# Vision tower layer: another order of the woven streams, and four neighbouring tokens on each partition

### Which function is being tuned?

```python
def _attn(q, k, v, scale):                      # tokenizer: four of these, D = 8
    w = jax.nn.softmax(jnp.einsum('bld,bmd->blm', q, k) / scale, axis=-1)
    return jnp.einsum('blm,bmd->bld', w, v)
ecg_out = qkv_ecg_inter + alpha * qkv_ecg_intra # pcg_out likewise, then concatenated to 128
...
h = jnp.concatenate([cls, h], axis=1)
logits = jnp.einsum('bhid,bhjd->bhij', q + rel_content_bias, k)
h = h + jnp.einsum('bhij,bhjd->bhid', jax.nn.sigmoid(logits), v)   # on layernorm(h)
...
vals, idx = jax.lax.top_k(softmax(xf @ Wr + br), 2)
y = relu(xf @ W1e + b1e) @ W2e + b2e            # expert e of 8, added with its weight
```

### What does the change do?

The lengths and spans of the weaving get other numbers, and the experts' shares of two batches lose a tile each. Token 4p+t of a batch now stands at partition p, place t (before: token 128t+p); the input, its columns in token order as before, is read through a strided view, and the token numbers, the loads of Z and the stores of the output follow. VectorE's reciprocals wait once for each bank, for its last max step, instead of for all sixteen steps.

```diff
@@ -90,7 +90,9 @@
     c[:, R_TILE:R_TILE + NFULL] = np.arange(NFULL)
     for k in range(2):
         at = R_ID + k * (B * LT + 1)
-        c[:, at:at + B * LT + 1] = 2 * (P * np.arange(B * LT + 1)[None, :] + p[:, None]) + k
+        t = np.arange(B * LT)[None, :]
+        c[:, at:at + B * LT] = 2 * (L * (t // LT) + LT * p[:, None] + t % LT) + k
+        c[:, at + B * LT] = 2 * (L * B + p) + k
     c[:, R_NOWHERE] = NOWHERE
     return c
 
@@ -129,16 +131,16 @@
 SCHED = parse("scha schb schc schd")
 CLASS = parse("cls0 clp0 cls1 cls2 clp2 cls3 clp3 cls4 cls5 clp5 cls6")
 LENGTH = {'k': 2.5, 'q': 2.0, 'v': 3.6, 'max': 0.56, 'neg': 2.5, 'shift': 5.5, 'rcp': 1.0, 'exp': 1.8, 'av': 1.2, 'ot': 0.0,
-          'norm': 3.0, 'ln1': 5.0, 'xT': 3.0, 'xp': 3.0, 'tk': 1.01, 'tq': 1.0, 'qp': 0.7, 'kp': 1.0, 'tanh': 2.54, 'use':
-          3.3, 'at': 0.0, 'mix': 1.55, 'mid': 3.0, 'lnb': 4.0, 'yT': 2.55, 'logits': 4.0, 'topa': 2.5, 'topb': 2.5, 'topc':
-          5.0, 'topd': 2.17, 'rank': 2.0, 'pos': 1.5, 'scha': 1.5, 'schb': 1.5, 'schc': 1.5, 'schd': 1.5, 'cls': 3.0, 'clp':
-          1.0, 'setup': 1.0, 'ft': 2.69, 'fu': 2.0, 'fy': 4.2}
-LONG = {('v', 1): 3.0, ('max', 15): 4.0, ('av', 0): 0.04, ('av', 2): 0.0, ('av', 4): 0.0, ('av', 6): 0.0, ('av', 7): 3.0,
+          'norm': 3.0, 'ln1': 5.0, 'xT': 3.0, 'xp': 3.0, 'tk': 1.01, 'tq': 0.85, 'qp': 0.7, 'kp': 0.9, 'tanh': 2.54, 'use':
+          3.3, 'at': 0.0, 'mix': 1.12, 'mid': 3.6, 'lnb': 3.8, 'yT': 2.55, 'logits': 4.96, 'topa': 2.5, 'topb': 1.95,
+          'topc': 2.91, 'topd': 1.28, 'rank': 2.0, 'pos': 1.8, 'scha': 1.5, 'schb': 1.5, 'schc': 2.1, 'schd': 1.5, 'cls':
+          3.0, 'clp': 1.0, 'setup': 0.3, 'ft': 2.69, 'fu': 2.0, 'fy': 4.2}
+LONG = {('v', 1): 3.0, ('max', 15): 4.0, ('av', 0): 0.0, ('av', 2): 0.06, ('av', 4): 0.0, ('av', 6): 0.0, ('av', 7): 3.0,
         ('tanh', 2): 0.0, ('tanh', 4): 0.0, ('tanh', 8): 0.0, ('tanh', 10): 0.14, ('tanh', 12): 0.0, ('tanh', 14): 0.0,
-        ('kp', 1): 4.0, ('v', 2): 4.32, ('exp', 5): 2.7}
-SPANS = {'proj': (-0.036, 0.492), 'heads': (0.205, 1.03), 'tokens': (0.03, 0.972), 'route': (1.06, 1.674), 'experts':
-         (0.052, 1.001), 'class': (-0.84, -0.1), 'last route': (0.127, 0.361), 'last gap': (-0.024, 0.517)}
-SHARE = [0, 6, 12, 18, 24, 36]
+        ('kp', 1): 4.0, ('exp', 5): 2.7, ('tanh', 7): 4.0, ('qp', 7): 2.98, ('v', 5): 2.4, ('qp', 3): 0.8}
+SPANS = {'proj': (-0.036, 0.492), 'heads': (0.205, 1.03), 'tokens': (0.024, 0.972), 'route': (1.06, 1.674), 'experts':
+         (0.052, 1.001), 'class': (-0.861, -0.077), 'last route': (0.059, 0.362), 'last gap': (0.046, 0.524)}
+SHARE = [0, 6, 11, 17, 24, 36]
 
 
 def experts(first, end):
@@ -270,6 +272,10 @@
 
 
 W_SLOT, W_READY, W_READ, W_BEFORE = places()
+
+
+def last_of(steps):
+    return {W_SLOT[s]: s for s in steps}.values()
 
 
 def slot(s, j=0):
@@ -355,6 +361,7 @@
         AC = ctx.enter_context(nc.psum_tensor("AC", [P, L], F32))
         Y = ctx.enter_context(nc.psum_tensor("Y", [P, L], F32))
 
+        xv = xin[:].rearrange("d (p t) -> d t p", t=LT)
         zc, oc = ot[0:B, 0, 0:2 * D].rearrange("p (s d) -> p s d", s=2), AT[0:B, 0, 0:D]
         ident = con[:, C_ID:C_ID + P]
         ones = con[:, C_ONES:C_ONES + P]
@@ -510,7 +517,7 @@
                         for k in range(RBUF):
                             sp.wait_ge(sc_done[k], 16 * ((NT - 1 - k) // RBUF + 1))
                     if i < B:
-                        src = Z[2 * L * i:2 * L * (i + 1), :].rearrange("(t p s) d -> p t s d", p=P, s=2)
+                        src = Z[2 * L * i:2 * L * (i + 1), :].rearrange("(p t s) d -> p t s d", p=P, s=2)
                         sp.dma_start(zb[:, i, :, :, :], src).then_inc(z_in[i], 16)
                     else:
                         sp.dma_start(zc, Z[2 * L * B:2 * TOK, :].rearrange("(b s) d -> b s d", s=2)).then_inc(z_in[i], 16)
@@ -701,7 +708,7 @@
                 elif kind == "sum":
                     act.wait_ge(sum_ready, i + 1)
                     if i < B:
-                        dst = A["out"][i, 1:L + 1, :].rearrange("(t p) d -> p t d", p=P)
+                        dst = A["out"][i, 1:L + 1, :].rearrange("(p t) d -> p t d", p=P)
                         act.dma_start(dst, te[:, i % OUTS, :].rearrange("p (t d) -> p t d", d=D)).then_inc(out_done[i % OUTS], 16)
                     else:
                         act.dma_start(A["out"][:, 0, :], oc).then_inc(out_done[i % OUTS], 16)
@@ -942,8 +949,8 @@
                     wait(dve, shift_rows, n + 1)
                     v.tensor_tensor(qs[:], qs[:], kk[:], ALU.add).then_inc(w_read[slot(s)], 1)
                 elif kind == "rcp":
-                    for k in range(LT * ATT):
-                        wait_read(dve, ("max", k, n))
+                    for k in last_of([("max", k, n) for k in range(LT * ATT)]):
+                        wait_read(dve, k)
                     link(v.reciprocal(den[:], den[:]))
                     link(v.tensor_tensor(den[:, :, :, 0], den[:, :, :, 0], ag[:].unsqueeze(1).to_broadcast([P, LT, 2]),
                                          ALU.mult))
@@ -1145,14 +1152,14 @@
                     if n == 0:
                         pe.wait_ge(first_in, 16 * len(FIRST))
                     wait(pe, xin_ready, 16 * (n + 1))
-                    mm(w, wqk[:, P:2 * P], xin[:], start=True, stop=True).then_inc(w_ready, 1)
+                    mm(w, wqk[:, P:2 * P], xv, start=True, stop=True).then_inc(w_ready, 1)
                 elif kind == "q":
                     if n == 0:
                         pe.wait_ge(wq_ready, 1)
-                    mm(w, wqk[:, 0:P], xin[:], start=True, stop=True).then_inc(w_ready, 1)
+                    mm(w, wqk[:, 0:P], xv, start=True, stop=True).then_inc(w_ready, 1)
                 elif kind == "v":
                     for k in range(2):
-                        ins = mm(w[:, k * ATT * C:(k + 1) * ATT * C], xin[:, tile(2 * i + k)], wv[:], start=True, stop=True)
+                        ins = mm(w[:, k * ATT * C:(k + 1) * ATT * C], xv[:, 2 * i + k, :], wv[:], start=True, stop=True)
                     ins.then_inc(w_ready, 1)
                 elif kind == "max":
                     t, at = divmod(i, ATT)
```

### What did one profiled run look like?

How to read it: one execution, slowest core, us unless ns; L and a number is a source line. 1 busy time by engine, 2 the same in 40 slices (tenths; PEclk the granted TensorE clock), 3 DMA queues, 4 the chain that set the end, 5 groups by cost and what they waited for, 6 DMA issues and landing times.

```text
span 791.9 us, 12758 instructions
## 1 busy us (share of the span) xinstructions
PE 675.0 (85%) x3950; PEld 425.5 (54%) x3950; DVE 391.6 (49%) x1251; ACT 446.9 (56%) x907; POOL 202.3 (26%) x234
## 2 busy tenths in 40 slices
PE   5885798799899889998999899989999998768850
PEld 3644444543554356456645664556457657768750
DVE  3616614752655376437634763476345643533225
ACT  1542875686386558655865586568655554324420
POOL 4002001204303120423042304230422353353330
PEclk8577999799969999999999999999999999889995
DMA  8500000000000701321132113211323457836848
GB/s 233 118 0 1 13 1 1 14 1 28 14 1 21 212 16 38 94 81 51 38 98 78 51 37 98 80 35 37 98 83 105 118 165 251 327 96 198 270 147 290
DMA packets 41905, 72.03 MB, mean 91 GB/s; under 512 B 7092, under 2 KB 27102, under 8 KB 41840
## 3 DMA queue, kind: packets, MB, share of 16 engines
q1 hardware_dynamic: 33184, 60.65, 25.4%
q0 software_dynamic: 4416, 8.48, 3.1%
q10 hardware_dynamic: 4240, 2.10, 0.9%
HBM read 60.03 MB, written 16.42 MB: 97 GB/s over the span
## 4 chain that ended last, share of the span: by engine, by line
PE 56%; issue 15%; DVE 11%; ACT 8%; POOL 4%; DMA 4%; SPq 1%; POOLq 0%; DVEq 0%; ACTq 0%
PE W L1203 10%; PE W L1268 8%; PE W L1263 7%; PE AC L1215 7%; PE Y L1225 5%; ACT W L636 4%; PE W L1174 3%; PE W L1162 3%; POOL Xs L565 2%; ACT te L643 2%; PE W L1130 2%; PE W L1131 1%; PE W L1132 1%; DVE qk L998 1%; PE W L1244 1%
## 5 line engine op out<-in xcount | busy, mean ns | idle before, releaser
L643 ACT ACTIVATE te<-W 128x1024 f32<-128x1024 f32 x128 | 131.9, 1033 | 58.3 <-PE W L1203 58.2
L1203 PE MATMUL W<-qk 64*128 64x512 f32 x768 | 126.2, 435 | 16.8 <-ACT W L636 11.5
L608 POOL DMA_INDIRECT Z<-ys,fr x72 | 72.7, 1010 | 229.5 <-DVE ys L1060 215.3
L698 ACT ACTIVATE hs<-W,fw 128x128 f32<-128x128 f32 x260 | 74.4, 373 | 73.2 <-PE W L1263 72.7
L636 ACT ACTIVATE W<-W,nm 128x512 f32<-128x512 f32 x128 | 85.4, 679 | 30.3 <-DVE nm L933 29.9
L1203 PEld LDWEIGHTS W<-qk 64*128 64x128 f32 x768 | 64.9, 189 | 58.4 <-issue 28.1
L933 DVE TENSOR_REDUCE nm<-W 128x1 f32<-128x512 f32 x128 | 80.5, 681 | 22.0 <-PE W L1162 21.9
L565 POOL DMA_INDIRECT Xs<-rows,posu x64 | 61.9, 967 | 109.8 <-DVE posu L773 92.8
L1263 PE MATMUL W<-fx,fw 128*128 128x128 f32 x520 | 74.4, 288 | 14.2 <-issue 9.6
L1263 PEld LDWEIGHTS W<-fx,fw 128*128 128x128 f32 x520 | 66.1, 197 | 33.4 <-issue 29.2
L631 ACT ACTIVATE xe<-W 128x1024 f32<-128x1024 f32 x64 | 64.3, 1028 | 30.8 <-PE W L1174 30.5
(11 more groups left out here) (238 smaller groups left out, 962.1 us busy)
## 6 DMA issues: line engine op xcount, KB each, us to landing
fw<-fwd SPq DMA_DIRECT2D x65, 578.0 KB, 4.2
fr<-Xs SPq DMA_DIRECT2D x72, 65.0 KB, 2.5
fwd<-in_w SPq DMA_DIRECT2D x2, 2048.0 KB, 14.9
qk<-Z SPq DMA_DIRECT2D x8, 512.0 KB, 8.9
qk<-fwd SPq DMA_DIRECT2D x7, 578.0 KB, 8.4
xin<-in_xT SPq DMA_DIRECT2D x8, 256.0 KB, 2.7
out<-te ACTq DMA_DIRECT2D x8, 256.0 KB, 5.0
Z<-ys,fr POOLq DMA_INDIRECT x72, 3.8
```

Of the source, the lines that this page charges most:

```text
L643: a.activation(te[:, at:at + 2, :], W[:, slot(s):slot(s) + 2, :], ACT.Tanh, scale=0.5 * float(DK) ** -0.5).then_inc(w_read[slot(s)], 1)
L698: ins = a.activation(hs[:, i % 2, f, :], W[:, slot(s), tile(f)], ACT.Relu, bias=weights_of(i)[:, FW_B1 + f:FW_B1 + f + 1])
L1203: ins = mm(W[:, slot(s, r), :], kp[head, j, tile(t)], qp[head, j, :], start=part == 0, stop=part == 2)
```

### What were the times without the change?

| what | value |
|---|---|
| median time of three runs | 789.7 us |
| profiled execution, its time | 793.75 us |
| its span | 791.9 us |
| mean granted clock of TensorE | 0.921 |
| TensorE (PE) busy | 675.0 us, 85% |
| ScalarE (ACT) busy | 446.9 us, 56% |
| VectorE (DVE) busy | 391.6 us, 49% |
| GpSimd (POOL) busy | 202.3 us, 26% |
| start of the load of Z | 768.80 us |

### What did the forecast say?

The prediction took TensorE to bound the steady stretch (busy 74.91 of 80 us) and summed 789.7 - 3 (weave) + 1 (strided reads) - 5 (tail) = 782.7, rounded to 783 us, range 771 to 794.

### Faster or slower?

The edit hardly moved the run time (+0.49%).

| | before | after |
|---|---|---|
| median time | 791.12 us (787.64 to 795.92, 18 runs) | 795.66 us (789.03 to 798.09, 18 runs) |
| ratio to before, 95% interval | 1 | 1.0049 [1.0026, 1.0071] |
| profiled execution, its time | 793.75 us | 789.03 us |
| its span | 791.9 us | 787.2 us |
| TensorE (PE) busy in it | 675.0 us | 682.5 us |

The change made the kernel slower by half a per cent, some 4 us, by the medians and the ratio. The profiled execution of after is the fastest of its 18 and that of before lies above its median, so the two spans stand the other way round; the times decide, and the traces are read for pieces.

The account below looks back on a forecast made before the run.

Parts of the forecast that it names:

- strided reads: 16 bytes between columns in k, q and v matmuls: k and q passes slowed a tenth to a quarter, 2 to 4 us; 1 taken.
- the weave: New order of steps: score passes farther apart recover part of TensorE's 11.5 us wait for ScalarE's exponentials; 3 us off.
- the tail: After the last scatter, loading Z (7.63 us) and waiting for output stores (7.48): larger pieces, adds become the limit; 5 us off.
- strongest way to the other side: Strided reads double k, q and v groups, about 36 us: 821 us at worst, about 800 without v; slower outcomes 0.12.
- The merged waits: Merged waits for the reciprocals on VectorE, off the path: forecast to change nothing.

### Why was the prediction wrong?

The prediction said 783 us (771 to 794) for a kernel that took 795.66 us, 1.0049 of before where 0.99 was forecast. Its three terms were 1 us lost by strided reads, 3 us won by the weave and 5 us won by the tail. All three were mis-sized, and the first one by so much that the sign turned: the strided reads cost 20 us. The weave won more than forecast, which hid much of that. That the time came out within 1% of before, an outcome given 0.43, is a loss and a gain that nearly cancel, and neither was foreseen at its size.

**The main cause: the strided k and q projections.** The prediction supposed that 16 bytes between neighbouring columns would slow these passes by a tenth to a quarter, 2 to 4 us, and took 1 us without saying why less. In the trace a pass of 512 columns went from 592 to 1079 ns, and a projection of two passes held TensorE 1.96 us instead of 1.02: 0.94 us for each of 14, 0.2 us for the two of the first batch together, some 13 us in all, on the engine that is busy 94% of the steady stretch (74.91 of 80 us). With the columns arriving in the order in which they are read, and all the rest of the change in place, the kernel took 774.67 us, 0.9796 of before. The stride thus turned a gain of 2% into a loss of 0.5%: it costs 2.5%, 20 us, some 3 us either way by the intervals. The Trainium skill's page "Advanced Engine Details and Errata", section "SBUF Cachelines", says that an access that falls in another 16-byte line each time is slower; the trace agrees for the moving operand, with 1079 against 592 ns. Only a step of 16 bytes was run, so which step begins to cost is not shown.

The prediction's strongest way to the other side was just this, a doubling of the k, q and v groups. It priced it by the groups' busy time, 36 us with v, gave 0.12 to all the slower outcomes together, and ended its range at 794, below the 800 and 821 us that it named for this way. It had no row for or against: no matmul operand of the kernel before was read with such a step. What was wrong there was v. Its strided operand is the weights, whose loads went from 189 to 325 ns, but they run beside the matmuls: four v matmuls hold TensorE 1.08 us instead of 1.02. With the weights of v alone read with the stride the ratio was 0.9827 [0.9764, 0.9891], near the 0.9796 of none; with k and q alone it was 1.0027 [0.9997, 1.0057], near the 1.0049 of all.

**The stride costs 20 us under the new order and 10 under the old.** With the old order of steps the new layout took 799.18 us with the strided reads and 789.58 us with the columns arriving in order (1.0105 and 0.9973). The records of the k and q passes grow by the same 13 us in both. What goes the other way is TensorE's clock: granted, as a mean over all runs, 0.923 with the stride and 0.935 without under the new order, 0.932 and 0.924 under the old. TensorE's busy time in the traces goes with it: 20.4 us more with the stride under the new order (682.5 against 662.1), 9.9 under the old (684.4 against 674.5). That the clock makes the difference between 20 and 10 fits these numbers but is not shown, and why it is lower with the stride in one order and higher in the other stays open.

**The weave: right in sign, far too small.** The prediction said that the order can only win idle time, and took 3 us, as a part of the 11.5 us that the heads' score matmuls wait for ScalarE's exponentials. The weave with the merged waits, alone, took 775.58 us, 0.9815 of before: 14.6 us. Yet that wait rose to 13.8 us, so the mechanism named was not the one at work. Nor was the gain only idle time. The spans of its profiled execution and of before differ by 20.8 us, more than the medians, as the one is the fastest of its runs and the other above its median. Of these, 11.9 us are TensorE busy for less time with the same 3950 matmuls (663.1 against 675.0 us), beside a granted clock of 0.937 against 0.921, and 8.9 are less idle time (108.0 against 116.9 us). Both pieces show in the closing stretch, from about 100 us after the last v projection to the last scatter: 147 us before, 138 with the new order, with 4.7 us less busy time and 4.3 us less idle time, at a clock of 0.98 instead of 0.93. Which of the new numbers brought this was not tried, so the cause of the weave's gain stays open.

**The tail: right in direction, half the size or less.** The prediction took 5 us off the 15.1 that the chain held for loading Z and waiting for the stores, and expected the adds to become the limit instead of the stores. From the last scatter to the end the trace went from 25.3 to 22.8 us; the layout alone, without strided reads, was worth 0.27% under the old order (0.9973 [0.9942, 1.0004]) and 0.19% under the new, 1.5 to 2 us, neither told from none by the times alone. The load's piece in the chain halved, from 7.63 to 3.60 us, but three pairs of adds now follow it instead of one, and the stores' piece stayed, 7.48 and 7.50. VectorE's adds waited 6.6 us for the loads instead of 8.8, and 3.5 us for the stores as before (3.4): the stores stayed a limit. There are four buffers for the sums, so the fifth sum still waits for the first store, 2.78 us of those 3.5. Larger pieces cut the packets of this stretch from 8544 to 2400, and the bytes, 6.31 MB, remained.

**The merged waits** of the reciprocals were forecast as nothing. They were only run together with the weave, so this is not shown.

The sum by the runs: 14.6 us won by the order and waits, some 1.5 by the layout, 20 lost by the strided reads, which leaves the 4 us by which the change is slower. The three come from differences of the same ratios, so that they add up is no separate proof.

### What carries over to other kernels?

A strided view of a matmul's moving operand adds no instruction, but it can nearly double the pass (592 to 1079 ns here): look at the byte step between neighbouring columns, and where another order is wanted, have the data arrive in that order if it can be prepared ahead of the launch, as here. Where a change has several parts, price each by itself on the engine that binds, and run each by itself: here a 2% gain was hidden behind a one-line view. A change's gain need not show in the wait that it seems aimed at; compare the granted clock and the total idle time too.

### What was not expected of the hardware?

- A step of 16 bytes between the columns of a 512-column pass takes it from 592 to 1079 ns, and the same step in a 128 by 128 weight load from 189 to 325 ns.
- The step cost almost nothing where the pass was slow already: in the first batch, where a pass took over 1 us before the change, the k and q projections grew by 0.07 and 0.13 us (2.05 to 2.12, 1.86 to 1.99), against 0.94 later. Why the passes were slow there is not shown.
- Packets cut from 8544 to 2400 for the same 6.31 MB did little for the tail. Its mean rate went from 243 to 263 GB/s, but that is the same bytes over a window 2 us shorter. In some 12 us when the transfers were dense the rate was 373 instead of 355 GB/s, 5% more:

```profile
DMA packets 8544, 6.31 MB, mean 243 GB/s; under 512 B 336, under 2 KB 8544, under 8 KB 8544
```

```profile
DMA packets 2400, 6.31 MB, mean 263 GB/s; under 512 B 336, under 2 KB 352, under 8 KB 2400
```

```profile
771.00:783.50 12.50, 0.00 (x0) 0.00 (x0) 6.63 (x10) 0.00 (x0) 0.00 (x0) 0.50 1.06 355
```

```profile
768.00:780.00 12.00, 0.00 (x0) 0.00 (x0) 6.65 (x10) 0.00 (x0) 0.00 (x0) 0.50 0.98 373
```

The first line is of before from 766 us on, the second of after from 764 us on; then the dense windows of before and of after.

- An order of steps that changes no instruction of TensorE's work went with a mean granted clock of 0.934 instead of 0.924 over all runs, and of 0.98 instead of 0.93 in the closing stretch of the profiled ones. What set the clock is not shown.
